# Four layer normalisations moved from VectorE to ScalarE, with their constants from GpSimd

## What was changed

The per-row mean and reciprocal deviation become a scale and an added term: GpSimd also makes -mean, and -mean times the reciprocal deviation. ScalarE then computes x * scale + term in one activation per sequence. The slots of the first two passages are altered for norms 1, 2 and 3; the steady table stays, but the slots now stand in ScalarE's stream.

```diff
 START_AT:
-    "mv1_done": 21, "norm1_done": 22, "x1l_ready": 24,
+    "mv1_done": 21, "norm1_done": 21, "x1l_ready": 24,
...
-"norm2_done": 8
+"norm2_done": 6
...
-"norm3_done": 24
+"norm3_done": 21
...
 ScalarE:
+            def normalise(dst, src, rv, i, count):
+                act.wait_ge(s[f"shift{i}_done"], count)
+                for b in range(G):
+                    last = nc.scalar.activation(dst[:, b], src[:, b], ACT.Identity, scale=rv[:, 1, b:b + 1],
+                                                bias=rv[:, 2, b:b + 1])
+                last.then_inc(s[f"norm{i}_done"], 1)
...
+                if slot == at["norm0_done"]:
+                    act.wait_ge(s["ld_x"], 16 * (g + 1))
+                    normalise(xwn, xw, rstd_w, 0, g + 1)
+                if slot == at["norm1_done"]:
+                    normalise(x1n, x1, rstd_1, 1, g + 1)
...
+                if slot == at["norm2_done"]:
+                    normalise(xfn, x23, rstd_f, 2, f + 1)
+                if slot == at["norm3_done"]:
+                    normalise(xfn, x23, rstd_f, 3, f + 1)
...
 GpSimd:
                 nc.gpsimd.tensor_tensor(rv[:, 0], mv[:, :, 1], eps[:], ALU.add).then_inc(s[f"var{i}_done"], 1)
+                nc.gpsimd.tensor_tensor(rv[:, 2], mv[:, :, 0], minus_one[:], ALU.mult).then_inc(s[f"var{i}_done"], 1)
...
-                pool.wait_ge(s[f"var{i}_done"], count)
+                pool.wait_ge(s[f"var{i}_done"], 2 * count)
                 nc.gpsimd.tensor_tensor(rv[:, 1], rv[:, 0], minus_half[:], ALU.pow).then_inc(s[f"rstd{i}_done"], 1)
+                pool.wait_ge(s[f"rstd{i}_done"], count)
+                nc.gpsimd.tensor_tensor(rv[:, 2], rv[:, 2], rv[:, 1], ALU.mult).then_inc(s[f"shift{i}_done"], 1)
...
 VectorE:
-            def normalise(dst, src, mv, rv, i):
-                for b in range(G):
-                    last = nc.vector.tensor_scalar(dst[:, b], src[:, b], mv[:, b, 0:1], rv[:, 1, b:b + 1],
-                                                   ALU.subtract, ALU.mult)
-                last.then_inc(s[f"norm{i}_done"], 1)
...
-                if slot == at["norm2_done"]:
-                    dve.wait_ge(s["rstd2_done"], f + 1)
-                    normalise(xfn, x23, mv_f, rstd_f, 2)
```

More of the change, by code:

```diff
@@ L98 @@
     "xmh_ready": 22,
-    "ffn_scaled": 4, "x2_ready": 4, "stat2_done": 4, "mv2_done": 7, "norm2_done": 8, "x2l_ready": 10,
+    "ffn_scaled": 4, "x2_ready": 4, "stat2_done": 4, "mv2_done": 7, "norm2_done": 6, "x2l_ready": 10,
     "ql_ready": 14, "kl_ready": 15, "vl_ready": 21, "max_ready": 17, "negmax_ready": 17, "rowinv_ready": 21,
-    "ptl_ready": 21, "ol_ready": 21, "x3_ready": 22, "stat3_done": 22, "mv3_done": 22, "norm3_done": 24,
+    "ptl_ready": 21, "ol_ready": 21, "x3_ready": 22, "stat3_done": 22, "mv3_done": 22, "norm3_done": 21,
     "xml_ready": 24,
@@ L181, in flamingo_kernel @@
         eps = sb("eps", [P, G])
+        minus_one = sb("minus_one", [P, G])
         scratch = sb("scratch", [P, 1])
@@ L194, in flamingo_kernel @@
         mv_w = sb("mv_w", [P, G, 2])
-        rstd_w = sb("rstd_w", [P, 2, G])
+        rstd_w = sb("rstd_w", [P, 3, G])
         x1 = sb("x1", [P, G, D])
@@ L199, in flamingo_kernel @@
         mv_1 = sb("mv_1", [P, G, 2])
-        rstd_1 = sb("rstd_1", [P, 2, G])
+        rstd_1 = sb("rstd_1", [P, 3, G])
         x23 = sb("x23", [P, G, D])
@@ L206, in flamingo_kernel @@
         mv_f = sb("mv_f", [P, G, 2])
-        rstd_f = sb("rstd_f", [P, 2, G])
+        rstd_f = sb("rstd_f", [P, 3, G])
         xh = sb("xh", [P, C, N], F32R)
@@ L263, in flamingo_kernel @@
         gate_hi_ready gate_lo_ready sign_neg sign_done split_hi_done split_lo_done
-        stat0_done mv0_done var0_done rstd0_done norm0_done ramp_added ktr_done exp_done
+        stat0_done mv0_done var0_done rstd0_done shift0_done shift1_done shift2_done shift3_done norm0_done ramp_added ktr_done exp_done
         q_scanned den_ready den_inv eav_ready p_scanned ebv_ready num_ready y_raw y_ready ytr_done x1_ready
@@ L849, in _ @@
             nc.gpsimd.memset(eps[:], EPS).then_inc(s["consts_pool"], 1)
+            nc.gpsimd.memset(minus_one[:], -1.0).then_inc(s["consts_pool"], 1)
             nc.gpsimd.iota(time_col[:], pattern=[[0, 1]], base=0, channel_multiplier=-1,
@@ L858, in _ @@
             nc.gpsimd.memset(earlier[:], 0.0).then_inc(s["consts_pool"], 1)
-            pool.wait_ge(s["consts_pool"], 4)
+            pool.wait_ge(s["consts_pool"], 5)
             for e in range(1, NE):
@@ L996, in wkv_slot @@
                     mean_var(stat_w, mv_w, 0, g + 1)
-                if slot == at["norm0_done"]:
-                    dve.wait_ge(s["rstd0_done"], g + 1)
-                    normalise(xwn, xw, mv_w, rstd_w, 0)
                 if slot == at["q_scanned"]:
@@ L1039, in wkv_slot @@
                     mean_var(stat_1, mv_1, 1, g + 1)
-                if slot == at["norm1_done"]:
-                    dve.wait_ge(s["rstd1_done"], g + 1)
-                    normalise(x1n, x1, mv_1, rstd_1, 1)
                 if slot == at["x1l_ready"]:
@@ L1100, in layer_slot @@
                     mean_var(stat_f, mv_f, 3, f + 1)
-                if slot == at["norm3_done"]:
-                    dve.wait_ge(s["rstd3_done"], f + 1)
-                    normalise(xfn, x23, mv_f, rstd_f, 3)
                 if slot == at["xml_ready"]:
@@ L1169, in _ @@
             dve.wait_ge(s["ld_ramp"], 16)
-            dve.wait_ge(s["consts_pool"], 5)
+            dve.wait_ge(s["consts_pool"], 6)
             nc.vector.tensor_scalar(ramp[:], ramp[:], 0.0, time_col[:], ALU.max, ALU.mult).then_inc(s["ramp_ready"], 1)
```

## The computation

```python
def _layernorm(x, axis=-1, eps=1e-05):
    m = jnp.mean(x, axis=axis, keepdims=True)
    v = jnp.var(x, axis=axis, keepdims=True)
    return (x - m) / jnp.sqrt(v + eps)

x = x + tanh(g_xattn[0]) * wkv_scan(w, u, _layernorm(x), ctx)                      # norm 0
x = x + tanh(g_ffn[0])   * relu_ffn_with_sign_weights(_layernorm(x))               # norm 1
x = x + tanh(g_xattn[1]) * attention(_layernorm(x), ctx, ctx, wq, wk, wv, wo)      # norm 2
x = x + tanh(g_ffn[1])   * moe_of_7_routed_and_1_shared_experts(_layernorm(x))     # norm 3
```

## The kernel as it stood

| | before |
|---|---|
| time, median of 3 runs (lowest to highest) | 526.43 us (526.18 to 526.62) |
| span of the profiled execution | 523.4 us |
| PE busy | 456.1 us (87%) |
| DVE busy | 402.6 us (77%) |
| POOL busy | 244.1 us (47%) |
| ACT busy | 209.4 us (40%) |
| period of a steady group | 56.8 us, of which PE is busy 54.9 |
| first 84 us | PE busy 35.5, DVE 62.8, POOL 60.8, ACT 33.0 |
| granted TensorE clock in the steady groups | 1.00 |
| chain that ended last | PE 70%, DVE 17%, POOL 8%, issue 3% |

### Its profile

How to read it: one execution, slowest core, us unless ns; L and a number is a source line. 1 busy time by engine, 2 the same in 40 slices (tenths; PEclk the granted TensorE clock), 3 DMA queues, 4 the chain that set the end, 5 groups by cost and what they waited for, 6 DMA issues and landing times.

```text
span 523.4 us, 10125 instructions
## 1 busy us (share of the span) xinstructions
PE 456.1 (87%) x3680; PEld 444.3 (85%) x3680; DVE 402.6 (77%) x854; ACT 209.4 (40%) x432; POOL 244.1 (47%) x256
## 2 busy tenths in 40 slices
PE   0164667989999999989998999999998999999996
PEld 0053557989999899989998999989998999999896
DVE  4976965799779976998779967997689865766654
ACT  1246373624452345433461446234443345242231
POOL 3379896552356244552456235714455234413122
PEclk9998775999999999999999999999999999999999
DMA  6444362011000010011001100001001000000000
GB/s 181 136 124 144 100 200 64 0 42 42 1 22 26 17 40 21 0 40 40 20 0 40 40 0 20 23 17 40 20 0 40 0 20 1 2 2 6 15 1 20
DMA packets 26759, 20.52 MB, mean 39 GB/s; under 512 B 2928, under 2 KB 26736, under 8 KB 26736
## 3 DMA queue, kind: packets, MB, share of 16 engines
q1 hardware_dynamic: 26736, 20.21, 13.1%
HBM read 18.11 MB, written 2.10 MB: 39 GB/s over the span
## 4 chain that ended last, share of the span: by engine, by line
PE 70%; DVE 17%; POOL 8%; issue 3%; DMA 1%; ACT 1%; DVEq 0%; SPq 0%; POOLq 0%; ACTq 0%
PE h L405 28%; PE side L405 21%; PE expert_out L405 17%; POOL moe_lo L832 4%; DVE xfn L894 3%; PE side L396 3%; DVE ea L1011 2%; DVE p_state L1014 2%; DVE work L977 1%; POOL hid_lo L783 1%; DVE x L1055 1%; DVE stat_f L881 1%; DVE x L1051 1%; DVE q_state L1021 1%; DVE xl L899 1%
## 5 line engine op out<-in xcount | busy, mean ns | idle before, releaser
L778 POOL TENSOR_TENSOR gated_lo<-work,gated_hi 128x512 fp32r<-128x512 f32 x64 | 82.8, 1293 | 112.8 <-ACT gated_hi L622 112.8
L405 PE MATMUL h<-xmh,moe_hi 128*128 128x256 f32 x512 | 84.4, 287 | 1.9 <-ACT cmp L626 1.1
L405 PE MATMUL h<-xmh,moe_lo 128*128 128x256 f32 x512 | 82.6, 284 | 0.0
L405 PE MATMUL h<-xml,moe_hi 128*128 128x256 f32 x512 | 82.4, 283 | 0.0
L622 ACT ACTIVATE gated_hi<-work 128x512 fp32r<-128x512 f32 x64 | 40.3, 629 | 86.2 <-DVE work L987 86.2
L405 PEld LDWEIGHTS h<-xmh,moe_hi 128*128 128x128 f32 x512 | 70.5, 191 | 2.7 <-issue 2.5
L405 PEld LDWEIGHTS h<-xmh,moe_lo 128*128 128x128 f32 x512 | 70.6, 190 | 0.0
L405 PEld LDWEIGHTS h<-xml,moe_hi 128*128 128x128 f32 x512 | 70.4, 190 | 0.0
L783 POOL TENSOR_TENSOR hid_lo<-hid,hid_hi 128x512 fp32r<-128x512 f32 x32 | 41.7, 1305 | 53.7 <-ACT hid_hi L632 53.6
L977 DVE SCALAR_TENSOR_TENSOR work<-expert_out,wgt,work 128x256 f32<-128x256 f32 x112 | 48.8, 477 | 10.5 <-PE expert_out L405 8.2
L982 DVE SCALAR_TENSOR_TENSOR work<-work,h 128x512 f32<-128x512 f32 x64 | 43.3, 676 | 12.2 <-ACT work L616 12.2
(11 more groups left out here) (184 smaller groups left out, 917.0 us busy)
## 6 DMA issues: line engine op xcount, KB each, us to landing
xw<-in_x SPq DMA_DIRECT2D x8, 256.0 KB, 3.0
vT<-in_ctxT_in SPq DMA_DIRECT2D x16, 128.0 KB, 2.3
ctxT_a<-in_ctxT_in SPq DMA_DIRECT2D x16, 128.0 KB, 2.3
ctx_a<-in_ctx_in SPq DMA_DIRECT2D x8, 256.0 KB, 2.9
more_raw<-in_W SPq DMA_DIRECT2D x8, 256.0 KB, 2.9
out<-work SPq DMA_DIRECT2D x8, 256.0 KB, 2.1
work<-in_W SPq DMA_DIRECT2D x6, 256.0 KB, 3.0
more_raw<-in_Wg SPq DMA_DIRECT2D x4, 256.0 KB, 2.8
```

The source lines that it names most:

```text
L405: last = nc.tensor.matmul(dst, a, b, start=(part == 0 and i == 0), stop=(part == parts - 1 and i == len(steps) - 1), skip_group_check=True)
L778: nc.gpsimd.tensor_tensor(flat(gated_lo[:, e % 2]), act_buf[:, e % 2], flat(f32(gated_hi[:, e % 2])), ALU.subtract).then_inc(s["glo_ready" ...
```

## A guess before measuring

TensorE was taken to set the end. Seven groups at 1.5 us saved give 10 us, less 1 us lost in the start: 9 us, so 526.4 becomes 517.5 us, between 512.5 and 525.

## Timing with the edit

The kernel now needs 1.3% less time.

| | before | after |
|---|---|---|
| time, median | 526.30 us (525.25 to 526.62, 4 runs) | 519.18 us (518.68 to 519.55, 4 runs) |
| ratio to before, 95% interval | | 0.9872 (0.9857 to 0.9887) |
| span of the profiled execution | 523.4 us | 517.7 us (its own time 519.55 us) |
| period of a steady group | 56.81 us | 55.10 us |
| first product of the first expert starts at | 84.78 us | 90.45 us |

The change saves 7.1 us. In the two profiled executions, where the spans differ by 5.7 us, that is two opposite parts: 11.4 us saved from the first expert product on (the loop), 5.7 us lost before it (the start).

What follows compares the result with a forecast made beforehand.

Steps and rivals of the forecast that it cites:

- TensorE waits for VectorE's queue: Steady group: TensorE's only two waits on other engines, 0.7 us before a transpose and 1.2 us before a product, hang on VectorE.
- The ceiling of 1.9 us a group: Steady group: the most that removing TensorE's waits could save, 13 us over seven groups.
- these 2.46 us: Steady group, second normalisation: time leaving VectorE's queue, so the split's low half starts about 2 us earlier, covering 1.2 us.
- the normalised tile stands 2.9 us after the statistics: Steady group: GpSimd about 1.5 us, ScalarE 0.94 us, plus hops; result near 224.5 instead of 225.37, covering 0.7 us.
- new waits: Steady group: about 0.4 us taken off; the first normalisation stands ahead of the router logits' copy in ScalarE's queue.
- My way to a slower kernel: First normalisation: ScalarE blocked on GpSimd, TensorE sees 2.4 us in seven groups, about 530 us; chance of slower 0.11.
- The loop's net of 10 us saved: Seven steady groups: 1.5 us saved in each after new waits, 10 us in all.
- The start's loss of 1 us: Start: uncontended normalisations some 0.7 us longer each, contended ones about 1 us shorter, counted as 1 us lost.
- The longer GpSimd chain: GpSimd's operations before ScalarE can normalise: two additions or multiplications, a power, one more multiplication; about 1.5 us.
- the mechanism of the loop: Steady groups: taking the second normalisation off VectorE's queue covers TensorE's waits of 0.7 and 1.2 us.
- the sign: Whole kernel: faster by over 0.2% with a chance of 0.82, within 0.2% 0.07, slower 0.11.

## Review

### Why the prediction was right, and which term was not

The main cause: the change got the second normalisation, ahead of the attention, out of a collision between VectorE and GpSimd. In the kernel before, its two instructions took 2.46 us on VectorE while GpSimd worked on large tiles, and TensorE waited 1.9 us in each steady group for them and for what stood behind them. With that normalisation alone on ScalarE the kernel took 513.29 us against 526.35 before; with the other three alone it took 532.97. And with every normalisation left on VectorE, but two GpSimd operations a slot or two later so that GpSimd is idle at that moment, the same two instructions took 0.73 us and the kernel 509.97 us. With those operations moved and the change made as well, it took 520.15 us, and the part of the span from the first expert product on (the loop) was 427.4 us, as with the change alone (427.25) and longer than with the move alone (422.8). So taking work off VectorE gave nothing by itself.

Point by point, the prediction of 517.5 us against 519.18 measured:

- That TensorE waits for VectorE's queue at the second normalisation, 0.7 us at the transpose of its result and 1.2 us at the low half of the split that follows, and nowhere else in a steady group: right. After, the wait for the low half is gone. The ceiling of 1.9 us a group was a little low: with the two GpSimd operations moved, the group fell by 2.37 us, from 56.81 to 54.44, and TensorE was busy for all of it.
- That the change takes these 2.46 us from VectorE's queue: right, but 1.73 of them were a collision and not work. The prediction speaks of contention in the start only and took the 2.46 us of the group as given, and so it missed the cheaper way, which is to move GpSimd's operations.
- That the normalised tile stands 2.9 us after the statistics instead of 3.7, which covers the wait at the transpose: nearly, 3.15 us. One activation took 0.594 us, not the 0.470 that I took from a row that reads PSUM; and GpSimd's last multiplication took 0.74 us instead of 0.26, beside a large VectorE product. So 0.24 us of the wait stayed.
- That new waits take back 0.4 us a group: right in place, more than twice too large. The new wait, for the copy of the router's logits that stands behind the first normalisation in ScalarE's queue, is 0.17 us. Only with the 0.24 us of the old wait that stayed do the two make 0.4 us; that the sum fits is luck. My way to a slower kernel, TensorE seeing 2.4 us of that queue in each group, did not happen in the loop.
- The loop's net of 10 us saved: measured 11.4 in the profiled executions.
- The start's loss of 1 us is the term that failed: up to the first expert product it was 5.7 us. I priced the normalisation's own instructions and did not ask what stands ahead of it and behind it in ScalarE's queue in the first two passages. Ahead of the first one stands a tanh that waits for a transfer, until 11.67 us; with the tanh put behind it the kernel took 516.44 us. Behind the fourth one stands a split whose input was ready earlier; with both places mended it took 514.13 us, and its first expert product began 0.36 us later than before. The longer GpSimd chain, which I did price, is next to nothing of it.

So the mechanism of the loop and the sign were right, and the total came close in part by luck: the loop gave 1.4 us more than I counted, while the start cost 4.7 us more.

The Trainium skill, page "SBUF — State Buffer", section "Who interferes with whom", says that a tensor_scalar on VectorE can run in a mode that needs a port pair shared with GpSimd, that whoever comes first holds it for its whole instruction, and that ScalarE never waits. The trace agrees: all 40 normalising instructions of the kernel before that met no GpSimd operation took 403 to 413 ns, all 24 that met one took 1162 to 1380 ns and ended 148 to 153 ns after a GpSimd operation did, and on ScalarE one took 583 to 603 ns always. That a port is what they share, no run here isolates.

What stays open: how much of the 2.37 us belongs to the normalisation and how much to the product behind it in VectorE's queue, which the move also freed (1.76 to 0.68 us). By an estimate from these rows most of it is the normalisation's: it gave the queue 1.73 us (2.46 to 0.73), and TensorE's two waits were 1.9 us.

### What to carry to other kernels

If one instruction of one size shows a minimum of 405 ns and a median of 1177 ns, look first at what runs on the neighbouring engine at those times: a shift of a slot or two may give more than a move to another engine. Before moving work to an engine with time to spare, read its queue in the fill phase too, what it waits for ahead of the new work and what is ready behind it. Test a move piece by piece: here one of four normalisations, moved alone, gave 13 us, and moving the other three cost 6 to 7 us.

### What the runs showed of the hardware that was not expected

- The collision slows both sides. GpSimd's 128x512 product took 1.33 us in the group before and 2.21 us beside VectorE's scan. A GpSimd multiplication of 128x2 took 0.74 instead of 0.20 us where it began 10 ns after a VectorE product of two tiles, and it ended 0.05 us after that product.
- ScalarE took 594 ns for 128x256 from SBUF with scale and added term per row, but 470 ns for the same size from PSUM with a scale alone.
- The transfer that the tanh of the gates waits for let it start at 11.67, 12.27 and 12.95 us in three kernels that issue the transfers in the same order.
